# Folding the q, k and v biases of a linear-attention block into its weights

**Profiler page.** How to read it: one execution, slowest core, us unless ns; L and a number is a source line. 1 busy time by engine, 2 the same in 40 slices (tenths; PEclk the granted TensorE clock), 3 DMA queues, 4 the chain that set the end, 5 groups by cost and what they waited for, 6 DMA issues and landing times.

```text
span 189.3 us, 3862 instructions
## 1 busy us (share of the span) xinstructions
PE 168.3 (89%) x1078; PEld 147.2 (78%) x1078; DVE 158.6 (84%) x511; ACT 103.5 (55%) x217; POOL 95.8 (51%) x237
## 2 busy tenths in 40 slices
PE   0589989999999999999999999999999998970593
PEld 0158878889989898879888988989898987960592
DVE  2899999768999879986998699879993897499793
ACT  0721661467716991679356953696269728861140
POOL 4061753472186707680677248643865145099120
PEclk9999999999999999999999999999999999996589
DMA  4788345501000400041002300040002000000205
GB/s 156 188 245 334 113 131 197 164 12 61 0 2 0 160 10 0 0 134 32 0 0 82 84 0 0 5 161 0 0 0 111 2 0 0 3 0 0 111 0 222
DMA packets 6601, 12.86 MB, mean 68 GB/s; under 512 B 1576, under 2 KB 2744, under 8 KB 6592
## 3 DMA queue, kind: packets, MB, share of 16 engines
q1 hardware_dynamic: 6592, 12.76, 20.2%
HBM read 8.56 MB, written 4.19 MB: 67 GB/s over the span
## 4 chain that ended last, share of the span: by engine, by line
PE 36%; POOL 24%; issue 21%; DVE 10%; POOLq 2%; DMA 2%; ACT 1%; SPq 1%; DVEq 0%; ACTq 0%
PE bank L265 6%; PE bank L266 6%; PE bank L267 6%; POOL h_lo L1022 5%; POOL x_all L1017 5%; PE bank L383 3%; POOL newt L999 3%; POOL newt L995 3%; POOL newt L997 3%; PE bank L371 3%; POOL rstd L1001 3%; PE bank L439 2%; DMA wqv_raw<-in_L_cond_Wq 2%; PE bank L354 2%; PE bank L362 2%
## 5 line engine op out<-in xcount | busy, mean ns | idle before, releaser
L995 POOL TENSOR_TENSOR newt<-rstd 128x4 f32<-128x4 f32 x42 | 8.9, 212 | 38.3 <-DVE rstd L533 36.2
L877 ACT ACTIVATE k_exp<-k_exp,k_bias 128x512 f32<-128x512 f32 x16 | 11.4, 716 | 29.7 <-DVE k_bias L605 29.7
L265 PE MATMUL bank<-wqv_hi,xT_hi 128*128 128x512 f32 x64 | 25.5, 399 | 0.0
L267 PE MATMUL bank<-wqv_hi,xT_lo 128*128 128x512 f32 x64 | 25.2, 394 | 0.0
L266 PE MATMUL bank<-wqv_lo,xT_hi 128*128 128x512 f32 x64 | 25.2, 394 | 0.0
L1017 POOL TENSOR_TENSOR x_all<-x_all,bo_all 128x1024 f32 (+1 forms) x8 | 19.1, 2386 | 4.4 <-DVE xhat L583 2.3
L610 DVE TENSOR_REDUCE q_max<-bank 128x8 f32<-128x256 f32 x32 | 13.5, 420 | 8.1 <-PE bank L271 7.4
L889 ACT ACTIVATE y_sb<-y_sb,y_bias,rstd 128x256 f32<-128x256 f32 x28 | 14.5, 591 | 9.5 <-POOL y_bias L1012 9.5
L1022 POOL TENSOR_TENSOR h_lo<-h_full,h_hi 128x512 fp32r<-128x512 f32 x12 | 15.3, 1294 | 7.2 <-ACT h_hi L912 7.2
L383 PE MATMUL bank<-att,qT 128*128 128x132 f32 x128 | 15.9, 277 | 0.5 <-DVE att L628 0.5
L371 PE MATMUL bank<-v_sb,k_sb 128*128 128x128 f32 x128 | 15.7, 276 | 0.0
(11 more groups left out here) (135 smaller groups left out, 482.9 us busy)
## 6 DMA issues: line engine op xcount, KB each, us to landing
x_all<-in_x SPq DMA_DIRECT2D x7, 512.0 KB, 3.3
out<-x_all SPq DMA_DIRECT2D x7, 512.0 KB, 2.8
mask_raw<-in_mask_BxSx_fk SPq DMA_DIRECT2D x8, 256.0 KB, 3.5
w_emb<-in_L_cond_W_emb SPq DMA_DIRECT2D x1, 1024.0 KB, 8.7
x_all<-in_x SPq DMA_DIRECT2D x2, 256.0 KB, 2.7
out<-x_all SPq DMA_DIRECT2D x2, 256.0 KB, 2.1
wk_raw<-in_L_cond_Wk SPq DMA_DIRECT2D x1, 256.0 KB, 3.2
wqv_raw<-in_L_cond_Wq SPq DMA_DIRECT2D x1, 256.0 KB, 3.5
```

Of the source, the lines that this page charges most:

```text
L265: nc.tensor.matmul(out_ap, lhsT=s_hi, rhs=m_hi, start=c == 0, stop=False)
L267: ins = nc.tensor.matmul(out_ap, lhsT=s_lo, rhs=m_hi, start=False, stop=c == C - 1 and last is None)
L995: nc.gpsimd.tensor_tensor(work[:], rstd[:], rstd[:], ALU.mult).then_inc(step_sem, 1)
```

**Timings so far.**

| what | value |
|---|---|
| time, median of 3 runs (lowest to highest) | 194.17 us (193.46 to 194.55) |
| the profiled execution: span of its records (its own device time is not listed apart from the three above) | 189.3 us |
| PE busy | 168.3 us, 89%, 1078 matmuls |
| PEld busy | 147.2 us, 78% |
| DVE busy | 158.6 us, 84%, 511 instructions |
| ACT busy | 103.5 us, 55%, 217 instructions |
| POOL busy | 95.8 us, 51%, 237 instructions |

**Reference program.**

```python
xn = _ln(x, ln_w, ln_b)                       # layer norm: xhat * ln_w + ln_b
q = xn @ Wq + bq
k = xn @ Wk + bk + (1.0 - src_mask) * -1000000.0
q = softmax(q.reshape(b, t, h, dh), axis=-1)
k = softmax(k.reshape(b, t, h, dh), axis=1)
v = ((xn @ Wv + bv) * src_mask).reshape(b, t, h, dh)
att = einsum('bnhd,bnhl->bhdl', k, v)
y = einsum('bnhd,bhdl->bnhl', q, att).reshape(b, t, d)
emb_out = (silu(emb) @ W_emb + b_emb)[:, None, :]
scale, shift = split(emb_out, 2, axis=2)
hh = _ln(y, ln2_w, ln2_b) * (1.0 + scale) + shift
return x + silu(hh) @ W_out + b_out
```

**Change tried.** A normalised token's channels sum to zero. The high and the low part of xT are now those of xhat + 1, so that a constant row added to the weights shows up as a constant times 256 (plus what the 1 itself brings). The row that is added holds ln_b @ W + bias, less the column sums of ln_w * W, over 256; TensorE forms it on all 128 partitions with `fold` (ln_b / 256 - ln_w / 256 along its free axis) and with one further matmul for the bias. VectorE then folds it into the weights while it multiplies ln_w in, and ScalarE and VectorE split the folded weights. The bias matmul of each token tile, the bias column of k and its two steps per sequence are gone. k's weights and mask are negated: the reduction is a minimum, and the exponential reads it as its bias with scale -1. The bias of k comes in a DMA of its own.

```diff
+        inv_d = sb("inv_d", [P, P])
+        fold = sb("fold", [P, C, P])
...
-                if last is not None:
-                    if before is not None:
-                        before(C)
-                    ins = nc.tensor.matmul(out_ap, lhsT=last[0], rhs=last[1], start=False, stop=True)
...
             def project_qv(n, t, first):
+                if first and t == 0:
+                    pe.wait_ge(w_lo_ready, 2)
...
-                              last=(ones[:], bqv_parts[:]), before=await_bias if first and t == 0 else None).then_inc(qv_mm, 1)
+                              lambda c: (wqv_hi[:, c, :], wqv_lo[:, c, :])).then_inc(qv_mm, 1)
...
+            def key_rows():
+                pe.wait_ge(wk_in, 32)
+                pe.wait_ge(fold_ready, 1)
+                rows = bank[K_ROWS_BANK][:, 0:D]
+                for c in range(C):
+                    nc.tensor.matmul(rows, lhsT=fold[:, c, :], rhs=wk_raw[:, c, :], start=c == 0, stop=False)
+                nc.tensor.matmul(rows, lhsT=inv_d[0:1, :], rhs=bk_in[:], start=False, stop=True).then_inc(k_rows_mm, 1)
+            def query_value_rows():
+                pe.wait_ge(wq_in, 16)
+                pe.wait_ge(wv_in, 16)
+                pe.wait_ge(bias_rows_in, 32)
+                rows = bank[QV_ROWS_BANK][:, :]
+                for c in range(C):
+                    nc.tensor.matmul(rows, lhsT=fold[:, c, :], rhs=wqv_raw[:, c, :], start=c == 0, stop=False)
+                nc.tensor.matmul(rows, lhsT=inv_d[0:1, :], rhs=bqv_in[:], start=False, stop=True).then_inc(qv_rows_mm, 1)
...
-            pe.wait_ge(cols_ready, 1)
-            bias_row()
+            pe.wait_ge(inv_d_ready, 1)
+            key_rows()
             first_transpose_x()
+            query_value_rows()
             pe.wait_ge(w_lo_ready, 1)
             first_project_k_hi()
-            bias_columns()
             transpose_late()
             first_project_k_lo()
-            pe.wait_ge(w_lo_ready, 2)
...
-                    nc.vector.tensor_tensor(xT_lo[:, c, :], bank[XT_BANKS[c]][:, :], xT_hi[:, c, :].bitcast(F32),
-                                            ALU.subtract).then_inc(xT_lo_ready, 1)
+                    nc.vector.scalar_tensor_tensor(out=xT_lo[:, c, :], in0=bank[XT_BANKS[c]][:, :], scalar=1.0,
+                                                   in1=xT_hi[:, c, :].bitcast(F32), op0=ALU.add,
+                                                   op1=ALU.subtract).then_inc(xT_lo_ready, 1)
...
+            def fold_key_rows():
+                dve.wait_ge(ln_w_neg_ready, 1)
+                dve.wait_ge(k_rows_mm, 1)
+                for c in range(C):
+                    nc.vector.scalar_tensor_tensor(out=wk_raw[:, c, :], in0=wk_raw[:, c, :], scalar=ln_w_neg[:, c:c + 1],
+                                                   in1=bank[K_ROWS_BANK][:, 0:D], op0=ALU.mult,
+                                                   op1=ALU.subtract).then_inc(w_ready, 1)
+            def fold_query_value_rows():
...
+            def rest_of_wqv():
+                for c in range(C):
+                    dve.wait_ge(w_hi_ready, C + c + 1)
+                    ins = nc.vector.tensor_tensor(wqv_lo[:, c, :], wqv_raw[:, c, :], wqv_hi[:, c, :].bitcast(F32), ALU.subtract)
+                ins.then_inc(w_lo_ready, 1)
...
                 y_stage[0]()
                 mask_k(i + 1, 1)
                 y_stage[1]()
-                shift_k(i + 1)
                 y_stage[2]()
-                bias_k(i + 1)
                 y_stage[3]()
...
             normalise_x(0)
-            rest_of_scaled(wk_lo, wk_raw, wk_hi, 1)
-            query_value_bias()
+            fold_key_rows()
             silu_cond()
+            rest_of_wk()
             rest_of_xT(0)
-            rest_of_scaled(wqv_lo, wqv_raw, wqv_hi, 2)
+            fold_query_value_rows()
             copy_late_cols()
-            key_bias()
+            rest_of_wqv()
             x_statistics(1)
...
-                    nc.scalar.activation(xT_hi[:, c, :], bank[XT_BANKS[c]][:, :], ACT.Copy).then_inc(xT_hi_ready, 1)
+                    nc.scalar.activation(xT_hi[:, c, :], bank[XT_BANKS[c]][:, :], ACT.Identity, bias=1.0).then_inc(xT_hi_ready, 1)
...
-                act.wait_ge(k_bias_ready, n + 1)
-                for c in range(C):
-                    nc.scalar.activation(k_exp[:, c, :], k_exp[:, c, :], ACT.Exp, bias=k_bias[:, c:c + 1],
+                for c in range(C):
+                    act.wait_ge(k_masked, n * C + c + 1)
+                    nc.scalar.activation(k_exp[:, c, :], k_exp[:, c, :], ACT.Exp, bias=k_neg_max[:, c:c + 1], scale=-1.0,
                                          accum_out=k_sum[:, c:c + 1]).then_inc(k_exp_ready, 1)
...
+            act.wait_ge(inv_d_ready, 1)
+            nc.scalar.activation(act_warm[:], inv_d[:, 0:1], ACT.Tanh)
...
+            for c in range(C):
+                ins = nc.scalar.activation(fold[:, c, :], inv_d[:], ACT.Identity, scale=ln_b_col[:, c:c + 1],
+                                           bias=ln_w_share[:, c:c + 1])
...
             split_hi_x(0)
+            for c in range(C):
+                act.wait_ge(w_ready, C + c + 1)
+                nc.scalar.activation(wqv_hi[:, c, :], wqv_raw[:, c, :], ACT.Copy).then_inc(w_hi_ready, 1)
```

More of the change, by code:

```diff
@@ L33 @@
 MASKED = -1000000.0
-LOWEST = -3.0e38
+HIGHEST = 3.0e38
 RSQRT_MAGIC = 0x5F3759DF
@@ L77, in block @@
         O_BANKS_LAST = [2, 3, 4, 0]
-        COLS_BANK, LATE_COLS_BANK, BIAS_COL_BANK, BIAS_ROW_BANK = 0, 3, 7, 6
+        COLS_BANK, LATE_COLS_BANK, K_ROWS_BANK, QV_ROWS_BANK = 0, 3, 7, 6
         EMB_BANK = 7
@@ L83, in block @@
         head_block = sb("head_block", [P, HC, DH])
-        ones = sb("ones", [P, P], F32R)
+        inv_d = sb("inv_d", [P, P])
+        fold = sb("fold", [P, C, P])
+        act_warm = sb("act_warm", [P, 1])
         wk_raw = sb("wk_raw", [P, C, D])
@@ L90, in block @@
         wo_hi, wo_lo = sb("wo_hi", [P, C, D], F32R), sb("wo_lo", [P, C, D], F32R)
-        early_vectors = [("ln_w", ln_w, C), ("ln_b", ln_b, C), ("bk", bk, C)]
+        early_vectors = [("ln_w", ln_w, C), ("ln_b", ln_b, C)]
         late_vectors = [("ln2_w", ln2_w, C), ("ln2_b", ln2_b, C), ("b_emb", b_emb, ME)]
@@ L102, in block @@
                 at += rows
-        ln_w_col, ln_b_col, bk_in, ln2_w_col, ln2_b_col, b_emb_col = (
-            col[name] for name in ("ln_w", "ln_b", "bk", "ln2_w", "ln2_b", "b_emb"))
+        ln_w_col, ln_b_col, ln2_w_col, ln2_b_col, b_emb_col = (
+            col[name] for name in ("ln_w", "ln_b", "ln2_w", "ln2_b", "b_emb"))
         cond_T = late_cols[:, 0:KE * B].rearrange("p (k b) -> p k b", k=KE)
[L106 to L109, removed]
+        ln_w_neg, ln_w_share = sb("ln_w_neg", [P, C]), sb("ln_w_share", [P, C])
+        bk_in, bqv_in = sb("bk_in", [1, D]), sb("bqv_in", [1, 2 * D])
         bo_all = sb("bo_all", [P, D])
@@ L128, in block @@
         k_exp = sb("k_exp", [P, C, S])
-        k_max, k_shift, k_bias, k_sum, k_rsum = (sb("k_max", [P, C]), sb("k_shift", [P, C]), sb("k_bias", [P, C]),
-                                                 sb("k_sum", [P, C]), sb("k_rsum", [P, C]))
+        k_neg_max, k_sum, k_rsum = sb("k_neg_max", [P, C]), sb("k_sum", [P, C]), sb("k_rsum", [P, C])
         k_sb, v_sb = sb("k_sb", [P, T, D]), sb("v_sb", [P, T, D])
@@ L153, in block @@
         w_hi_ready, w_lo_ready, newton_step = sem("w_hi_ready"), sem("w_lo_ready"), sem("newton_step")
-        bias_col_mm, bias_row_mm, bias_step, bias_ready = (
-            sem("bias_col_mm"), sem("bias_row_mm"), sem("bias_step"), sem("bias_ready"))
+        inv_d_ready, fold_ready, k_rows_mm, qv_rows_mm, w_ready, ln_w_neg_ready = (
+            sem("inv_d_ready"), sem("fold_ready"), sem("k_rows_mm"), sem("qv_rows_mm"), sem("w_ready"),
+            sem("ln_w_neg_ready"))
         cond_tanh_ready, cond_silu_ready, late_cols_mm, late_cols_ready, emb_mm, emb_step, mod_ready = (
@@ L164, in block @@
         ln1_step, seed1, xhat_ready, xT_lo_ready = sem("ln1_step"), sem("seed1"), sem("xhat_ready"), sem("xT_lo_ready")
-        k_masked, k_step, k_bias_ready = sem("k_masked"), sem("k_step"), sem("k_bias_ready")
+        k_masked = sem("k_masked")
         q_max_ready, q_shifted = sem("q_max_ready"), sem("q_shifted")
@@ L217, in _ @@
             sp.dma_start(wk_raw[:], Wk.rearrange("(c p) n -> p c n", p=P)).then_inc(wk_in, 16)
+            sp.dma_start(bk_in[:], bk.rearrange("(a d) -> a d", a=1)).then_inc(wk_in, 16)
             sp.dma_start(wqv_raw[:, :, 0:D], Wq.rearrange("(c p) n -> p c n", p=P)).then_inc(wq_in, 16)
@@ L256, in _, with split_product @@
         def _(pe):
-            def split_product(out_ap, stationary, moving, last=None, before=None):
+            def split_product(out_ap, stationary, moving):
                 for c in range(C):
-                    if before is not None:
-                        before(c)
                     s_hi, s_lo = stationary(c)
@@ L266, in split_product @@
```

(77 more changed lines are left out.)

**Estimate beforehand.** A loop through y bounds the middle steps, VectorE step 0, TensorE partly step 1 and the last. From 194.2 us, plus 1.0 (start), minus 1.4 (step 1 and last), middle about zero: about 193.8 us, range 191.3 to 195.8.

**Effect.** New time over old: 0.985, so faster.

The changed kernel takes 190.99 us (median of four runs, 189.98 to 191.44) against 194.36 us for the kernel before (193.46 to 194.56) measured beside it. The ratio on record is 0.985, with a 95% interval of 0.980 to 0.989; the two medians divided give 0.983. The change made the kernel faster by 1.5 to 1.7%.

A forecast was written before the change was run, and what follows sets the result against it.

The forecast's parts named there:

- the faster case: Whole kernel: faster than the kernel before by over 0.5%, chance 0.32.
- the two steps for k: Middle steps, VectorE: without k's bias steps GpSimd gets its seed sooner, 0.1 us gained, 0.35 at most.
- a loop through y: Middle steps: transposes, xT copies, GpSimd's Newton chains and y_sb, 19.9 us around; TensorE's 0.93 us mostly becomes waiting.
- The rival in which TensorE alone binds: Whole kernel: TensorE alone sets the pace, 187 to 188 us; no chance of its own given.
- The four middle steps change by about zero: Steps 2 to 5: k's steps gain 0.1 us, the biased xT_hi loses 0.1 to 0.2 us, about zero.
- The bias on the copy to xT_hi: Middle steps: xT_hi's copies take a bias, estimated to lose 0.1 to 0.2 us.
- another small operation of VectorE would be held in k_shift's place: Middle steps: without k's bias steps, VectorE's next small operation is likely held; k_shift was held 1.26 us, until h_lo ended.
- The first full step and the last give back 0.9 and 0.5 us: Step 1 and the last step, partly bound by TensorE: about 0.9 and 0.5 us gained.
- The start costs 1 us: Start: step 0, bound by VectorE, keeps about 1 us of the 1.4 us delay to q and v's first projection.
- q and v's first projection: Start, TensorE: this projection begins 1.4 us later, after the new row passes and a chain VectorE, ScalarE, VectorE.

**Why the measured time came out 2.8 us under the forecast.**

The prediction said 193.8 us, 191.3 to 195.8, with an unchanged time as the likeliest case (0.41) before a faster one (0.32). Measured were 190.99 us, 0.3 us below the lower end of that range, and the faster case. The main cause of the measured gain is shown by putting things back: with the bias matmuls alone put back the changed kernel took 192.88 us, with VectorE's two small steps per sequence for k's bias alone 191.68 us, and with both 193.56 us, which is the time of the kernel before (ratio 1.000, 0.996 to 1.003). Removing the bias matmuls is about 1.9 us of the gain, and removing the two steps for k about 0.7 us (0.9 us in the traced steps). The new start is even with the old one as that usually ran.

**TensorE waits for a loop through y between the first and the last steps, so what is taken from it there becomes waiting: right.** With the bias matmuls put back the four middle steps took 78.38 us, exactly as without them; TensorE's wait of 0.77 us before the transposes of k vanished instead. Of the 7.5 us that 32 matmuls hold TensorE, 1.6 us showed in the first full step and in the last one (0.72 and 0.90 us in the traces). The rival in which TensorE alone binds (187 to 188 us) was wrong for this reason.

**The four middle steps change by about zero: wrong in size, 0.9 us were gained.** Two terms were off. The bias on the copy to xT_hi was priced at 0.1 to 0.2 us a step from a read that also had a scale; the copies took 1.09 us for a pair before and after, 594 ns each on average in both. And the two steps for k were priced at 0.1 us, by how much sooner GpSimd gets the seed of its second Newton chain (0.07 us measured). With them that chain also took 4.52 us, without them 4.31 us; why some of its operations were longer is not shown. Put back alone, the two steps brought the four middle steps from 78.38 to 79.25 us. That another small operation of VectorE would be held in k_shift's place was forecast rightly: it took 1.18 us.

**The first full step and the last give back 0.9 and 0.5 us: right in kind, the last too small.** The traces show 0.8 and 1.0 us.

**The start costs 1 us: the step that failed, through its base.** The forecast added the cost of the new start to the median time, but took the old start from one trace. That execution was 2.5 us shorter up to the first normalisation of y than a second traced one (spans of 189.3 and 191.8 us at the same kernel). Against the short one the new start lost 2.3 us, more than the 1 us forecast (q and v's first projection began 2.95 us later, where 1.4 was forecast); against the other it gained 0.2 us. What makes the usual start of before long is shown: GpSimd's addition of b_out holds up VectorE's last bias step, 2.77 us instead of 0.68, TensorE waits, and its next matmuls run at half clock. With that addition moved behind VectorE's weights the kernel before took 191.78 us instead of 193.66. The changed start has no such bias step; while GpSimd adds, its VectorE mostly reads PSUM or waits for TensorE (3.1 us in the trace), and the same move took it only from 190.99 to 190.30 us, which is within the spread of its runs. Against the old start without the collision the new one is 1.5 us longer in the traces (42.21 against 40.73 us to the first normalisation of y). So about half of the gain over the kernel before (1.9 of 3.4 us by those runs) is there because the old start usually lost time that the trace behind the forecast did not show. The forecast had no such term; that the change avoids the collision was not foreseen, and is luck. A page whose span lies 4.9 us under the median time was the sign, though it could be read only afterwards: the changed kernel's executions lie 1.8 us over their spans.

Summed over the stretches, from the second trace of before (193.58 us, close to its median) to the trace of the changed kernel: -0.2 (start) - 0.8 (first full step) - 0.9 (four middle steps) - 1.0 (last) + 0.4 (tail) = -2.5 us, the difference of the spans 191.8 and 189.3. The times differ by 2.8 to 3.4 us, depending on which runs of before are taken; the rest is within their spread.

**What to carry to other kernels.**

Before a start is priced from a trace, put the traced execution's time beside its span: one profile can be of an unusual execution. Here a collision of two engines, which depends on when a small DMA lands and on how far the other engine has come, was enough for 2.5 us, with the half clock that followed it. An engine that is 89% busy need not set the pace: work taken from it pays only in the stretches where nothing else closes a loop around it, here the first full step and the last. In a loop closed by a chain of tiny operations, look for what shifts or lengthens that chain; two small operations on another engine were worth 0.2 us a step.

**What the runs showed of the hardware.**

A bias of 1.0 on ScalarE's copy of 128x512 from PSUM cost nothing: 594 ns on average with and without it.

Which of two engines is held cannot always be told from the order of their starts. In the changed kernel VectorE's wk_lo (two operands in SBUF) began at 10.47 us and took 0.67 us, and GpSimd's mask operation, begun at 10.62 us, took 1.51 us where it takes 1.12 in a middle step. With both parts put back, GpSimd's addition of b_out began at 11.58 us, before wk_lo at 11.92; yet wk_lo took 0.67 us and the addition 3.22 us.

GpSimd's operations on 128x4 took 0.20 us, or 0.24 to 0.28 us in some of the places where VectorE normalised x at the same time, and 0.20 in others.

The tail varied with TensorE's clock. In the trace of the changed kernel TensorE had no matmul from 169 to 177 us, its granted clock fell to the half level (1.2 GHz) at 172 us, and it was still there when the last transposes began. It was back at full (2.4 GHz) just after 182 us (windows: busy times of PE, PEld, DVE, ACT and POOL, granted clock, DMA):

```profile
181.00:182.00 1.00, 1.00 (x7) 1.00 (x7) 1.00 (x3) 0.67 (x2) 0.00 (x0) 0.50 0.00 0
182.00:183.00 1.00, 1.00 (x10) 1.00 (x10) 0.90 (x2) 0.56 (x1) 0.96 (x1) 0.96 0.00 0
```

In the changed kernel with GpSimd's first addition later it was at full from 180 us on:

```profile
180.00:181.00 1.00, 1.00 (x11) 1.00 (x10) 0.96 (x3) 0.40 (x2) 0.00 (x0) 1.00 0.00 0
```

There the tail was 28.05 us long, here 28.40. That is where 0.4 us of the gain in front were lost in the traced execution; what fixes the moment of the rise was not tested. (The page of the kernel before shows the lower clock in slices 37 to 39 of its 40; the last is nearly at full again.)
